# Second expert layer of a four-block network: sorted rows turned by PE and copied by ACT, two output banks

## The edit

Before, each quad's rows come by two transposing DMAs, which put the high and the low part, turned, into one of four buffers (two in `wB`, two in `wA`). After, one ordinary DMA brings the quad's rows as they lie into one of four buffers (two in `xs_t`, two in `wA`), PE turns them with eight float16 transposes into PSUM bank 0 between the first `hidden1` of the quad before and its first `output1`, and ACT copies the whole bank, 128 x 1024 float16, to one of two buffers in `wB` behind the first pair of Gelus. The load into a buffer now waits for the transposes that read it, and no longer for the products; the first two loads no longer wait for the end of the attention. Bank 0 was the third of the three banks that `output1` wrote in turn, so the outputs now alternate between banks 6 and 7, and each output waits for the copy of the one two before it.

```diff
@@ -247,8 +247,9 @@
             s_hi[:].rearrange("p t c n -> p (t c n)"), s_lo[:].rearrange("p t c n -> p (t c n)"),
             xT_hi[:, 0:2 * S], xT_lo[:, 0:2 * S])]
         zeros16 = zeros.bitcast(F16)
-        xg1 = [room.bitcast(F16).rearrange("p (q a n) -> p q a n", q=2, a=2)[:, k]
-               for room in (wB[:].rearrange("p a n -> p (a n)"), wA_rows[:].rearrange("p q t n -> p (q t n)")) for k in range(2)]
+        xs1_t = [room[:].rearrange("p q t n -> p (q t n)").bitcast(F16).rearrange("p (q t a n) -> p q t a n", q=2, t=TB, a=2)[:, k]
+                 for room in (xs_t, wA_rows) for k in range(2)]
+        xg1 = wB[:].rearrange("p a n -> p (a n)").bitcast(F16).rearrange("p (q a n) -> p q a n", q=2, a=2)
         yg1 = [stage[:].rearrange("p (t k d) -> p t k d", t=JT, k=K1) for stage in (stage_a, stage_b)]
 
         in_x = [sem(f"in_x{b}") for b in range(B)]
@@ -343,6 +344,8 @@
         gath1 = [[sem(f"gath1_{b}_{t}") for t in range(TB)] for b in range(2)]
         in_xs1 = [sem(f"in_xs1_{k}") for k in range(XS1)]
         y_st1 = [sem("y_st1_0"), sem("y_st1_1")]
+        xs1_tr = sem("xs1_tr")
+        xg1_done = sem("xg1_done")
         h1_mm = sem("h1_mm")
         gelu1 = sem("gelu1")
         lo1 = sem("lo1")
@@ -397,7 +400,7 @@
 
         def out_bank(n):
 
-            return (6, 7, 0)[n % 3]
+            return 6 + n % 2
 
         def qk_bank(m):
 
@@ -481,13 +484,13 @@
                 b, k = q // QB, q % QB
                 if k == 0:
                     sp.wait_ge(scattered1[b], 16 * JT * K1)
-                if q == 0:
+                if q == 2:
                     sp.wait_ge(p_lo_odd, B * JT)
                     sp.wait_ge(p_lo_even, B * JT)
                 if q >= XS1:
-                    sp.wait_ge(h1_mm, 2 * (q - XS1 + 1))
-                for a in range(2):
-                    sp.dma_start_transpose(xg1[q % XS1][:, a, :], xs1_dram[b][k * N:(k + 1) * N, a * D:(a + 1) * D]).then_inc(in_xs1[q % XS1], 16)
+                    sp.wait_ge(xs1_tr, q - XS1 + 1)
+                sp.dma_start(xs1_t[q % XS1].rearrange("p t a n -> p t (a n)"),
+                             xs1_dram[b][k * N:(k + 1) * N, :].rearrange("(t p) d -> p t d", p=P)).then_inc(in_xs1[q % XS1], 16)
 
             def rows_out(q):
 
@@ -724,6 +727,12 @@
                 if 2 <= q < QUADS - 2:
                     scaled_weights(q - 2)
 
+            def features1(q, par):
+
+                act.wait_ge(xs1_tr, q + 1)
+                after(act, h1_mm, (q - 1) * 2)
+                nc.scalar.copy(xg1[:, par].rearrange("p a n -> p (a n)"), ps[:, 0, :].bitcast(F16)).then_inc(xg1_done, 1)
+
             def low_sums(q, pr):
 
                 n = 2 * q + pr
@@ -741,6 +750,8 @@
                     nc.scalar.activation(h32[:, buf, :], ps[:, 2 + buf, :], ACT.Gelu, scale=1.0 / WS)
                     after(act, y1_mm, q * 2 + pr - 3)
                     nc.scalar.activation(h_hi[:, buf, :], ps[:, 2 + buf, :], ACT.Gelu, scale=1.0 / WS).then_inc(gelu1, 1)
+                    if pr == 0 and q + 1 < Q1:
+                        features1(q + 1, 1 - par)
                     if q > 0:
                         low_sums(q - 1, pr)
 
@@ -877,6 +888,7 @@
             outputs_and_tokens(B)
             token_exp(B - 2)
 
+            features1(0, 0)
             for q in range(Q1):
                 if q == 1:
                     token_deviations(B - 1)
@@ -1509,6 +1521,16 @@
                     pe.wait_ge(lo_made, NB + i - 3)
                 turn([xh[:, i % 2, t, :] for t in range(TB)], turn_bank(i, k), transposed)
 
+            def turned1(q, par):
+
+                pe.wait_ge(in_xs1[q % XS1], 16 * (q // XS1 + 1))
+                after(pe, xg1_done, q)
+                both = ps[:, 0, :].bitcast(F16)
+                for a in range(2):
+                    for t in range(TB):
+                        ins = nc.tensor.transpose(both[:, a * N + t * P:a * N + (t + 1) * P], xs1_t[q % XS1][:, t, a, :], ident16[:])
+                ins.then_inc(xs1_tr, 1)
+
             def experts_of1(tile, n):
 
                 return nc.values_load_multi_w_load_instructions(
@@ -1522,11 +1544,11 @@
             def hidden1(q, pr, par, pair):
                 buf = 2 * par + pr
                 if pr == 0:
-                    pe.wait_ge(in_xs1[q % XS1], 32 * (q // XS1 + 1))
+                    pe.wait_ge(xg1_done, q + 1)
                 after(pe, gelu1, q * 2 + pr - 3)
                 for i in range(2):
                     t = 2 * pr + i
-                    xi = (xg1[q % XS1][:, 0, t * P:(t + 1) * P], xg1[q % XS1][:, 1, t * P:(t + 1) * P])
+                    xi = (xg1[:, par, 0, t * P:(t + 1) * P], xg1[:, par, 1, t * P:(t + 1) * P])
                     for c in range(NI1):
                         w = ds((pair[i] * NI1 + c) * P, P)
                         o = ps[:, 2 + buf, (i * NI1 + c) * P:(i * NI1 + c + 1) * P]
@@ -1538,7 +1560,7 @@
                 buf = 2 * par + pr
                 n = 2 * q + pr
                 pe.wait_ge(lo1, n + 1)
-                after(pe, y1_cp, n - 2)
+                after(pe, y1_cp, n - 1)
                 for i in range(2):
                     t = 2 * pr + i
                     o = ps[:, out_bank(n), i * 2 * P:(i + 1) * 2 * P]
@@ -1557,6 +1579,7 @@
                 for pr in range(2):
                     hidden1(q, pr, par, experts[2 * pr:2 * pr + 2])
                     if pr == 0 and q + 1 < Q1:
+                        turned1(q + 1, 1 - par)
                         if q + 1 == 2 * QB:
                             pe.wait_ge(r_tex, 2 * B)
                         if not more:
@@ -1709,6 +1732,7 @@
             pe.wait_ge(x3_done, B)
             pe.wait_ge(r_lgread, B - 1)
             pe.wait_ge(r_cntread, B - 1)
+            turned1(0, 0)
             before, experts, more = None, experts_of1(0, TB), experts_of1(TB, (AT_ONCE - 1) * TB)
             for q in range(Q1):
                 before, experts, more = quad1(q, q % 2, before, experts, more)
```

## What the kernel has to compute

```python
# x: (4, 1024, 128) float32; B = 4 sequences, D = 128
x = x + _L0_attn_ref(_layernorm(x), W)                 # a gated scan along the sequence
x = x + _L0_ffn_ref(_layernorm(x), ...)                # 8 experts, one for each token
x = x + _L1_attn_ref(_layernorm(x), wq, wk, wv, wo)    # attention over 1024 positions
x = x + _L1_ffn_ref(_layernorm(x), ...)                # below
return x

def _L1_ffn_ref(hidden_states, router_w, router_b, w1, b1, w2, b2):
    E, K = 16, 4                                       # w1: (16, 128, 256), w2: (16, 256, 128)
    probs = jax.nn.softmax(hidden_states @ router_w + router_b, axis=-1)
    topw, topi = jax.lax.top_k(probs, K)
    topw = topw / jnp.sum(topw, axis=-1, keepdims=True)
    combine = jnp.sum(jax.nn.one_hot(topi, E) * topw[..., None], axis=2)
    def body(acc, expert):
        w1e, b1e, w2e, b2e, ce = expert
        hmid = jax.nn.gelu(x @ w1e + b1e, approximate=False)
        return (acc + (hmid @ w2e + b2e) * ce[:, None], None)
    ...
```

## Baseline

| what | before |
|---|---|
| median of 3 runs | 763.76 us (762.52 to 766.01) |
| profiled execution, its own time | 759.29 us |
| span of the profiled execution | 757.4 us |
| busy: PE, DVE, ACT, POOL | 498.3, 510.9, 396.3, 369.8 us |
| mean busy share of the DMA engines from the two ordinary queues | 30.8% and 11.3% |

### Its profile

The page is one execution under the profiler, slowest core; times in us unless marked ns, Lnnn a source line. Parts: engine busy times, 40 slices in busy tenths (PEclk is TensorE's granted clock), DMA queues, the critical chain, the costliest instruction groups (busy, mean ns, idle before and its releaser), DMA issues. The chain is left out here.

```text
span 757.4 us, 16168 instructions
## 1 busy us (share of the span) xinstructions
PE 498.3 (66%) x5469; PEld 396.8 (52%) x5480; DVE 510.9 (67%) x1336; ACT 396.3 (52%) x762; POOL 369.8 (49%) x371
## 2 busy tenths in 40 slices
PE   2463640899992348897979855678888678878100
PEld 1231640789881124654737455577787667867100
DVE  4589984467677896768798866668644665856222
ACT  3574640356548147366565763577666446665000
POOL 4000047500706903212047577775787777777374
PEclk9787555899995669998989977799999989999655
DMA  8993003723321060000001142266898679787221
GB/s 242 407 419 123 1 25 119 257 61 86 106 65 56 14 222 1 1 2 1 2 25 50 39 88 67 70 145 148 183 182 163 134 152 199 181 188 148 79 66 52
DMA packets 122907, 86.51 MB, mean 114 GB/s; under 512 B 60400, under 2 KB 110272, under 8 KB 122832
## 3 DMA queue, kind: packets, MB, share of 16 engines
q1 hardware_dynamic: 112592, 64.49, 30.8%
q0 software_dynamic: 10240, 20.99, 11.3%
HBM read 26.72 MB, written 46.14 MB: 96 GB/s over the span
## 5 line engine op out<-in xcount | busy, mean ns | idle before, releaser
L1549 PE MATMUL ps<-w_parts,h_parts 128*128 x384 | 83.6, 283 | 34.9 <-DVE h_parts L1328 24.8
L1328 DVE TENSOR_TENSOR h_parts<-h,h_parts 128x512 f16<-128x512 f32 x96 | 66.3, 691 | 47.6 <-ACT h_parts L743 43.9
L1378 PE MATMUL ps<-wB,w_hi 128*128 128x128 f16 x384 | 86.6, 225 | 10.1 <-issue 5.5
L741 ACT ACTIVATE h<-ps 128x512 f32<-128x512 f32 x96 | 57.7, 601 | 58.5 <-PE ps L1534 56.3
L1534 PE MATMUL ps<-sel,c_rows 128*128 128x128 f16 x384 | 86.3, 225 | 0.0
L1379 PE MATMUL ps<-wB,w_hi 128*128 128x128 f16 x384 | 85.9, 224 | 0.0
L1380 PE MATMUL ps<-wB,w_lo 128*128 128x128 f16 x384 | 85.8, 223 | 0.0
L610 POOL DMA_INDIRECT stage_b<-ys_scratch,pos x64 | 62.3, 974 | 30.7 <-issue 30.7
L1550 PE MATMUL ps<-w_parts,h_parts 128*128 x384 | 76.9, 225 | 0.0
L610 POOL DMA_INDIRECT stage_a<-ys_scratch,pos x64 | 65.9, 1030 | 19.5 <-issue 19.2
L571 POOL DMA_INDIRECT h_parts<-ys_scratch,pos x32 | 30.6, 958 | 73.6 <-DMA ys_scratch<-ysb 64.5
(11 more groups left out here) (286 smaller groups left out, 1933.8 us busy)
## 6 DMA issues: line engine op xcount, KB each, us to landing
xs_scratch<-ysb SPq DMA_DIRECT2D x30, 512.0 KB, 10.8
ys_scratch<-ysb SPq DMA_DIRECT2D x60, 256.0 KB
xs_t<-xs_scratch SPq DMA_DIRECT2D x12, 256.0 KB, 3.1
x<-in_L_attn_x_dram SPq DMA_DIRECT2D x4, 512.0 KB, 6.0
stage_a<-in_L_ffn_W_dram SPq DMA_DIRECT2D x1, 2048.0 KB, 8.4
stage_b<-in_L_ffn_W_dram SPq DMA_DIRECT2D x1, 2048.0 KB, 14.3
stage_a<-in_L_ffn_w_dram SPq DMA_DIRECT2D x1, 2048.0 KB, 10.2
stage_b<-in_L_ffn_w_dram SPq DMA_DIRECT2D x1, 2048.0 KB, 16.2
```

The source lines that it names most:

```text
L741: nc.scalar.activation(h32[:, buf, :], ps[:, 2 + buf, :], ACT.Gelu, scale=1.0 / WS)
L1328: TT(h_lo[:, buf, :], h32[:, buf, :], h_hi[:, buf, :], ALU.subtract).then_inc(lo1, 1)
L1378: mm(out, a[0], b[0], start=True, stop=False)
L1549: mm(o, h_hi[:, buf, cols], both, start=c == 0, stop=False)
```

## Measured

The kernel now needs 1.9% more time.

| what | before | after |
|---|---|---|
| median, first measurement | 764.88 us | 776.58 us |
| ratio of the two | | 1.0189, 95% interval 1.0116 to 1.0262 |
| median, measured again beside a control | 762.27 us | 774.56 us |
| ratio of the two | | 1.0158, 95% interval 1.0126 to 1.0190 |
| span of the profiled execution | 757.4 us | 775.9 us |

The account below looks back on a forecast made before the run. POOL's nearly unbroken indirect DMAs pace later quads and end the kernel, while the loop sets POOL's two waits. 763.8 + 5 (dispatch 3 later) - 2.5 (less contention) = about 766 us, range 756 to 776.

Parts of the forecast that it names:

- PE's short waits for rows: PE in the loop: nothing counted back for its short waits for rows, since later quads are paced by POOL.
- The stalls for gathers absorb part of that: DVE's stalls waiting for gathers, as the 2.64 us before 701.33, absorb part of the loop's later end; no size given.
- the loop at 4.7 us a quad and its end near 710 us: Quads behind 532 us: 4.7 us each instead of 4.1, so 38 quads end near 710, against 705 before.
- eight transposes at 0.55 us: PE, each quad: eight added small instructions cost 0.55 us, at the third window's mean of 38.89 us for 565.
- Dispatch 3 late by some 5 us: Up to quad 8: 9.4 us of ACT copies, about half falling into idle time, so dispatch 3 starts some 5 us later.
- 2 to 3 us back from less contention: POOL's indirect DMAs: the transposing transfers go, DMA share 0.84 falls, and 2 to 3 us come back.
- the prediction's strongest way to be not slower: POOL's instructions stretched mainly by transposing transfers: 127 at 1.25 us give back 12 us, ending near 757; faster by over 0.5%: 0.27.
- The third bank was slack; I price its loss at zero: Output banks in PSUM: going from three to two costs nothing, 0 us.

## Looking back

### Why the prediction was wrong

The measured kernel was 12 us slower than before (ratios 1.0189 and 1.0158 in two measurements); the prediction said 766 us, 2 us slower, and its range ended at 776 us, between the two medians of 776.58 and 774.56. Slower was the direction that it held likeliest. The size was wrong, because a term was put at nothing that turned out to be most of the loss.

**The main cause, which the prediction left out: the loads came too late.** The changed kernel issues the load for a quad at the same place as the old one, behind the store of the quad four before it, but reads it most of a quad earlier, since PE now turns the rows during the quad ahead. An ordinary load took 3.1 to 3.5 us from issue to landing; in a case from the old kernel's trace the place of the transposes came 2.5 us after the issue, where the old first reader came 5.1 us after it. So PE stood idle for rows, 19.0 us in one trace and 22.4 us in another, and the load became part of a ring: store, load behind it, transposes, products, addition, store. The ring set 4.37 us a quad (551.68 to 586.64 us of the trace). With the queue's order changed so that each load is issued one quad earlier, and all else kept, the kernel took 764.5 us against 762.07 us (ratio 1.0029, interval 0.9998 to 1.0061), and those waits were gone: 9.9 of the 12.3 us, taken from the two differences to the kernel before. The counterpart holds in sign: the old kernel with its loads one quad later took 825.38 us against 762.27 us.

The failed step is the sentence that counted nothing for PE's short waits for rows, because later quads are paced by POOL. It priced the waits that the old kernel had, 7.9 us in its trace, and not what the edit did to the distance between a load and its first reader, which the diff shows.

**Where the time went.** Counted from the start of dispatch 2 (the scatters of sequence 2), POOL's gathers of sequence 1 ended at 179.4 us before, 184.8 us after and 184.3 us with the early loads: up to there, early or late loads made no difference to POOL. Then POOL had to pause in the changed kernel, 7.55 us in one trace and 9.71 in another, as the store of quad 35 came late (189.2 us in place of 173.5). With the early loads there was no pause. The last gather ended at 272.4 us before, 286.0 after and 276.4 with the early loads.

**"The stalls for gathers absorb part of that", with the loop at 4.7 us a quad and its end near 710 us.** The slack against POOL was real, but it ran out, and behind the pause the loop set the end: DVE's waits for the gathers of sequence 2 between 660 us and the end of the loop fell from 12.2 to 1.1 us. The price of a quad had the wrong reason. The prediction put eight transposes at 0.55 us on top of 4.1. With the early loads a quad took 3.95 us between the stores of quads 8 and 21, as long as before, and with ordinary loads and nothing turned 3.75 us; so the whole turning cost about 0.2 us a quad in the loop, and the ordinary loads gave as much back. The changed kernel took 4.39 and 4.68 us there. From 545 to 580 us of its trace, PE waited 2.2 us for rows, most of its surplus over the early loads (some 2.8 us, an estimate from 474 and 514 matmuls).

**Dispatch 3 late by some 5 us.** POOL scatters sequence 3 when DVE has its positions. The mechanism was right, the size too small. Counted as above, the scatters began at 48.4 us before, and at 57.3 and 55.2 us in two traces of the changed kernel, so 7 to 9 us later. With early loads it was still 57.3, so the loads are no part of it. With early loads and the copy cut from 1024 to 128 columns (1.02 to 0.27 us each) it was 53.6: by these traces some 3.7 us is the length of the copy. The rest was not separated; with two output banks alone the scatters began at 49.3 us, so about 1 us of it can be the banks. PE waited 7.3 us in five pieces for ACT's copy of the turned rows, all before the positions, and four of them where ACT, which takes its work in order, copied them only behind the token work of sequence 3; with the short copy that was still 5.0 us.

**"2 to 3 us back from less contention".** The amount was met by luck, as the reason was not. Without the pause, POOL's 127 intervals from dispatch 3 to the last gather of sequence 2 took 1.33 us each after, against 1.35 before, so 2 us. But the old kernel with two banks, ordinary loads and nothing turned was slower (768.52 against 762.07 us), and its dispatch 3 took 50.4 us in place of 45.8, although the DMA share from 545 to 580 us had fallen from 0.90 to 0.65. Taking the transposing transfers away did not speed POOL up, so the prediction's strongest way to be not slower, 12 us from shorter POOL instructions, had nothing under it.

**"The third bank was slack; I price its loss at zero".** Right within the measurement. With two banks alone the old kernel took 763.28 us against 762.07 us, ratio 1.0004, interval 0.9973 to 1.0036, although PE's wait for the DVE addition rose from 6.5 to 25.9 us: its wait for the low part fell from 24.8 to 1.4 us.

**What is settled and what is not.** Late loads are about 10 of the 12 us; from the two ratios and their intervals I estimate 6 to 13 us. The ACT copy's length can make up the remaining 2 to 3 us: with early loads and a short copy the kernel was at 0.9994 of before (interval 0.9965 to 1.0022), and eight of its ten runs were below all eleven with the full copy. The remainder itself is not clear of noise (0.9998 to 1.0061). The kernel with early loads is 9 us behind at the positions and yet ends only 2.4 us behind by the medians (4.0 us in the traces); in them POOL's dispatch 3 took 43.2 in place of 45.8 us and the gathers of sequence 0 41.2 in place of 43.9. Why they did was not tested.

### What to carry to other kernels

When a step is put between a load and its first use, the reader of the load moves forward: count how far ahead the load is issued, in time and not in buffers. A ring of four buffers does not help when the load stands in its queue behind a store that becomes ready only one quad ahead. Of two waits that stand side by side and end on the same engine, one can grow fourfold and cost nothing if the other shrinks by as much; compare their sum, and the pace of the loop per step, before calling either of them a cost. And in the chain that ended last, look for a part that comes back at even distance: here store, load and transposes, every two quads.

### What the runs showed of the hardware

- Eight transposes of 128 x 128 float16 in a row took 0.61 us at the full clock and 1.01 to 1.06 us at half. Together with the copy that follows them they lengthened the step little, in a loop in which PE had been idle for 13% of the time (545 to 580 us): 3.95 us a quad with early loads and turning, 3.75 with ordinary loads and nothing turned.
- The queue needed 2.5 us to issue a pair of transposing loads of 256 KB in all, and 0.51 us for one ordinary load of the same bytes.
- POOL's indirect DMA instructions take 0.94 to 0.97 us, or 1.2 to 1.7 us for some of them. In five traces, from dispatch 2 to the last gather of sequence 2, 121 of the 131 long ones (over 1.2 us) overlap the DVE subtraction with two inputs in SBUF (h32 and h_hi), against 307 of 585 short ones. Behind the loop, where this subtraction does not run, none of the 32 gathers of sequence 3 was long, in any of the eight traces. The section "SBUF: two separate sides" of "SBUF — State Buffer" in the Trainium skill says that DVE and GpSimd share one pair of SBUF ports, which one of them holds for a whole instruction; a DVE operation with two SBUF inputs takes it only against a GpSimd operation that reads SBUF. The traces fit that, but no run took the subtraction away, and none shows whether these POOL instructions read SBUF through the pair, so it is a correlation.
- A stretch of 3.3 us with PE busy for 0.86 us was followed by 3 us at half the clock, so waits of PE, for rows among them, were paid a second time there in slower products.
